# Rounded numbers of a quantised self attention, transposed in float32 with their rounding offset

### What does this kernel compute?

```python
def activation_quant(x):
    scale = 127.0 / jnp.clip(jnp.max(jnp.abs(x), axis=-1, keepdims=True), EPS_Q)
    y = jnp.clip(jnp.round(x * scale), -128, 127) / scale
    return x + jax.lax.stop_gradient(y - x)

def bitlinear(x, w, g):
    xq = activation_quant(rmsnorm(x, g))
    wq = weight_quant(w)
    return jnp.einsum('btc,oc->bto', xq, wq)

q = bitlinear(x, wq, gq)   # k and v alike, each with its own gain and weight
...
return bitlinear(y, wo, go)
```

### Which lines change?

VectorE's two passes that take `ROUND` off (`own_ints`, and the last line of `own_out_ints`) are gone, and so are their bf16 tiles. TensorE transposes the float32 numbers with the offset still in them; they need twice the PSUM space, so the third matrix goes into `bank_k`. ScalarE's copies out of PSUM add `-ROUND` as a bias. The square of the output gets a scratch tile of its own. For the first item TensorE waits until VectorE has copied the ternary weights out of `bank_k`.

```diff
@@ gpsimd, own_gains
-                after(pool, own.ints_ready, u)
+                if u >= 1:
+                    pool.wait_ge(st.tr_done, OWN_AT[u - 1] + 1)
@@ tensor
             def own_front(u, i):
-                pe.wait_ge(own.ints_ready, u + 1)
+                pe.wait_ge(own.rounded, u + 1)
                 after(pe, st.tr_copied, i)
                 after(pe, st.kb_ready, 2 * i)
-                tr = bank_tr[:, :].bitcast(BF16)
+                if u == 0:
+                    pe.wait_ge(wtr_copied[0], 1)
                 for n in range(3):
                     for k in range(KC):
-                        c = KC * n + k
-                        last = transpose(tr[:, c * P:(c + 1) * P], zi[:, n, k * P:(k + 1) * P], ident_bf[:])
+                        dst = bank_tr[:, (KC * n + k) * P:(KC * n + k + 1) * P] if n < 2 else bank_k[:, k * P:(k + 1) * P]
+                        last = transpose(dst, z[:, n, k * P:(k + 1) * P], ident[:])
                 last.then_inc(st.tr_done, 1)
...
             def own_out_transposes(u):
-                pe.wait_ge(own.oints_ready, u + 1)
+                pe.wait_ge(own.orounded, u + 1)
                 bank_p0_read()
-                tr = bank_p[0][:, 0:P].bitcast(BF16)
                 for k in range(KC):
-                    last = transpose(tr[:, k * P:(k + 1) * P], oi[:, k * P:(k + 1) * P], ident_bf[:])
+                    last = transpose(bank_p[0][:, k * P:(k + 1) * P], osq[:, k * P:(k + 1) * P], ident[:])
...
-                        pe.wait_ge(wtr_copied, 2)
+                        pe.wait_ge(wtr_copied[1], 1)
                     own_queries_keys(i + 1)
@@ vector
-            def own_ints(u):
-                dve.wait_ge(own.rounded, u + 1)
-                if u >= 1:
-                    dve.wait_ge(st.tr_done, OWN_AT[u - 1] + 1)
-
-                dve.tensor_scalar(zi[:].rearrange("p n d -> p (n d)"), z[:].rearrange("p n d -> p (n d)"),
-                                  -ROUND, 127.0, ALU.add, ALU.min).then_inc(own.ints_ready, 1)
-
             def own_square(u):
                 dve.wait_ge(st.o_ready, OWN_AT[u] + 1)
-                dve.tensor_tensor_reduce(osq[:], own_o[:], own_o[:], 1.0 / D, RMS_EPS, ALU.mult, ALU.add,
+                dve.tensor_tensor_reduce(squares[:], own_o[:], own_o[:], 1.0 / D, RMS_EPS, ALU.mult, ALU.add,
                                          small[:, u % 2, 0:1]).then_inc(own.sumsq_ready, 1)
...
+                after(dve, own.ot_done, u)
                 dve.tensor_scalar(osq[:], own_o[:], sm[:, 6:7], ROUND, ALU.mult, ALU.add).then_inc(own.orounded, 1)
-                dve.wait_ge(own.orounded, u + 1)
-                after(dve, own.ot_done, u)
-                dve.tensor_scalar(oi[:], osq[:], -ROUND, 127.0, ALU.add, ALU.min).then_inc(own.oints_ready, 1)
@@ scalar
-                copy(ziT[:].rearrange("p a b c -> p (a b c)"),
-                     bank_tr[:, :].bitcast(BF16)[:, 0:3 * D]).then_inc(st.tr_copied, 1)
+                act.activation(ziT[:, 0:2].rearrange("p a b c -> p (a b c)"), bank_tr[:, :], ACT.Identity,
+                               bias=round_col[:, 1:2])
+                act.activation(ziT[:, 2].rearrange("p b c -> p (b c)"), bank_k[:, 0:D], ACT.Identity,
+                               bias=round_col[:, 1:2]).then_inc(st.tr_copied, 1)
...
-                copy(oiT[:].rearrange("p a b -> p (a b)"),
-                     bank_p[0][:, 0:P].bitcast(BF16)).then_inc(own.ot_copied, 1)
+                act.activation(oiT[:].rearrange("p a b -> p (a b)"), bank_p[0][:, 0:D], ACT.Identity,
+                               bias=round_col[:, 1:2]).then_inc(own.ot_copied, 1)
```

More of the change, by code:

```diff
@@ L119, in __init__ @@
         self.rounded = sem(f"{name}_rounded")
-        self.ints_ready = sem(f"{name}_ints_ready")
         self.k_ready = sem(f"{name}_k_ready")
@@ L128, in __init__ @@
         self.orounded = sem(f"{name}_orounded")
-        self.oints_ready = sem(f"{name}_oints_ready")
 def program(nc, x, ctx_in, xWq, xbq, xWk, xbk, xWv, xbv, xWo, xbo, awq, awk, awv, awo,
@@ L176, in program @@
         warm = sb("warm", [P, 1])
-        round_col = sb("round_col", [P, 1])
+        round_col = sb("round_col", [P, 2])
         x_sb = sb("x_sb", [P, T, D])
@@ L208, in program @@
         z = sb("z", [P, 3, D])
-        zi = sb("zi", [P, 3, D], BF16)
         ziT = sb("ziT", [P, 3, KC, P], BF16)
@@ L218, in program @@
         small = sb("small", [P, 2, 8])
-        oi = sb("oi", [P, D], BF16)
+        squares = sb("squares", [P, D], BF16)
         oiT = sb("oiT", [P, KC, P], BF16)
@@ L296, in program @@
         wabs_ready, wtot_done, wscale_ready, wrounded = (sem(n) for n in ("wabs_ready", "wtot_done", "wscale_ready", "wrounded"))
-        wclip_ready, wtr_done, wtr_copied = sem("wclip_ready"), sem("wtr_done"), sem("wtr_copied")
+        wclip_ready, wtr_done, wtr_copied = sem("wclip_ready"), sem("wtr_done"), [sem("wtr_copied0"), sem("wtr_copied1")]
         bv_spread, bo_total, bo_folded, bo_added = (sem(n) for n in ("bv_spread", "bo_total", "bo_folded", "bo_added"))
@@ L321, in program @@
         block = stack.enter_context(nc.Block())
-        CONSTS, TABLES, HEADS_MADE = 17, 9 + LANES, 8
+        CONSTS, TABLES, HEADS_MADE = 18, 9 + LANES, 8
         @block.sync
@@ L408, in _ @@
             const(pool.memset(v_bd[S:P, :, :, :, 2 * HD + 1], 1.0))
-            const(pool.memset(round_col[:], ROUND))
+            const(pool.memset(round_col[:, 0:1], ROUND))
+            const(pool.memset(round_col[:, 1:2], -ROUND))
             const(pool.memset(ones[:], 1.0))
@@ L1108, in ternary_columns @@
                 dve.tensor_copy(wtern[:, 2 * h:2 * h + 2].rearrange("p w k d -> p (w k d)"),
-                                bank_[:, :].bitcast(BF16)).then_inc(wtr_copied, 1)
+                                bank_[:, :].bitcast(BF16)).then_inc(wtr_copied[0], 1)
             def own_factors():
@@ L1184, in step @@
                     own_residual(added)
-                if (u := item(i + 1, "own")) is not None:
-                    own_ints(u)
                 if t in (0, T - 1):
@@ L1260, in expert_norms @@
                                              ALU.mult, ALU.add).then_inc(xr_ready, 1)
-            dve.wait_ge(own.oints_ready, T)
+            dve.wait_ge(own.ot_done, T)
             expert_norms(0)
@@ L1522, in ternary_columns @@
                 copy(wtern[:, 2 * h:2 * h + 2].rearrange("p w k d -> p (w k d)"),
-                     bank_[:, :].bitcast(BF16)).then_inc(wtr_copied, 1)
+                     bank_[:, :].bitcast(BF16)).then_inc(wtr_copied[1], 1)
             def ternary_rounds(lo, hi):
@@ L1528, in ternary_rounds @@
                     v = wraw[:, w].rearrange("p k d -> p (k d)")
-                    act.activation(v, v, ACT.Identity, scale=wrecip[:, w:w + 1], bias=round_col[:]).then_inc(wrounded, 1)
+                    act.activation(v, v, ACT.Identity, scale=wrecip[:, w:w + 1], bias=round_col[:, 0:1]).then_inc(wrounded, 1)
             for n, w in enumerate((xWq, xWk, xWv, xWo)):
```

### Where does the old version spend its time?

One profiled execution on the slowest core, in us unless ns is written; L12 is line 12 of the kernel. 1 busy time (PEld: TensorE's weight loads), 2 busy tenths in 40 slices (PEclk: granted clock), 3 DMA queues, 4 the chain that ended last, 5 costly groups with the idle time before them and its releaser, 6 DMA issues.

```text
span 381.9 us, 8720 instructions
## 1 busy us (share of the span) xinstructions
PE 311.5 (82%) x2859; PEld 196.5 (51%) x2860; DVE 226.9 (59%) x548; ACT 167.4 (44%) x322; POOL 173.6 (45%) x225
## 2 busy tenths in 40 slices
PE   2888879989787876539157999999999999999980
PEld 2766557757575544318122555555555555555550
DVE  2478937787698987654774444555545555544410
ACT  2345775866757765213421333333433334443330
POOL 4026436282748633220044266665565655456411
PEclk9999999999999989555568999999999999999996
DMA  8917057195390300000164235444434445444310
GB/s 246 206 46 232 6 202 253 42 312 215 95 344 6 112 3 1 2 0 0 47 198 161 71 97 109 110 119 123 104 98 98 108 108 135 120 100 97 85 23 0
DMA packets 26104, 42.32 MB, mean 111 GB/s; under 512 B 2902, under 2 KB 20188, under 8 KB 26076
## 3 DMA queue, kind: packets, MB, share of 16 engines
q0 software_dynamic: 7680, 17.92, 19.4%
q10 hardware_dynamic: 10544, 16.78, 13.0%
q1 hardware_dynamic: 7852, 7.26, 7.0%
HBM read 37.71 MB, written 4.75 MB: 111 GB/s over the span
## 4 chain that ended last, share of the span: by engine, by line
PE 62%; DVE 21%; issue 5%; ACT 5%; DMA 2%; POOL 2%; POOLq 0%; ACTq 0%; DVEq 0%; SPq 0%
PE score_banks L936 19%; PE bank_o L959 18%; PE bank_p L599 7%; PE bank_tr L599 4%; PE bank_o L733 3%; PE score_banks L691 2%; PE bank_k L880 2%; DVE rmax L1018 2%; DVE probs L1025 2%; ACT ziT L1436 2%; DMA ctx_sb<-in_ctx 1%; DVE kb L1011 1%; PE bank_v L641 1%; DVE amax L1123 1%; DVE zi L1137 1%
## 5 line engine op out<-in xcount | busy, mean ns | idle before, releaser
L1436 ACT ACTIVATE x_sb<-w_sb 128x1024 f32 x40 | 42.3, 1059 | 111.8 <-PE bank_o L962 100.9
L936 PE MATMUL score_banks<-w_sb,wproj 128*64 x160 | 74.6, 610 | 1.3 <-DVE wproj L1379 0.8
L939 PE MATMUL score_banks<-xr,wproj 128*64 128x512 f32 x160 | 74.6, 610 | 0.0
L959 PE MATMUL bank_o<-w_sb,pT 128*64 x320 | 72.4, 379 | 0.9 <-issue 0.9
L962 PE MATMUL bank_o<-x_sb,pT 128*64 128x256 f32 x320 | 72.4, 379 | 0.0
L1365 DVE TENSOR_TENSOR probs<-score_banks,b_rows 128x512 f32<-128x512 f32 x40 | 27.7, 692 | 55.7 <-PE score_banks L939 55.7
L584 POOL DMA_INDIRECT out<-wproj,target_i x20 | 32.2, 1609 | 61.8 <-DVE wproj L1389 45.9
L959 PEld LDWEIGHTS bank_o<-w_sb,pT 128*64 128x64 f32 x320 | 43.8, 137 | 32.0 <-issue 11.9
L962 PEld LDWEIGHTS bank_o<-x_sb,pT 128*64 128x64 f32 x320 | 43.8, 137 | 0.0
L599 PE MATMUL bank_p<-ident,probs 128*128 128x128 f32 x288 | 43.7, 287 | 0.0
L936 PEld LDWEIGHTS score_banks<-w_sb,wproj 128*64 128x64 f32 x160 | 20.6, 139 | 40.2 <-issue 40.2
(11 more groups left out here) (226 smaller groups left out, 559.6 us busy)
## 6 DMA issues: line engine op xcount, KB each, us to landing
w_sb<-in_L_ffn_w ACTq DMA_DIRECT2D x15, 1024.0 KB, 7.5
rows<-xr SPq DMA_DIRECT2D x1, 1056.0 KB, 5.5
ctx_sb<-in_ctx SPq DMA_DIRECT2D x16, 64.0 KB, 3.5
w_sb<-in_L_ffn_w SPq DMA_DIRECT2D x1, 1024.0 KB, 7.5
out<-x_sb SPq DMA_DIRECT2D x1, 1024.0 KB, 7.7
x_sb<-in_x SPq DMA_DIRECT2D x1, 640.0 KB, 6.4
wproj<-rows,source_i POOLq DMA_INDIRECT x20, 2.9
b_rows<-in_L_ffn_b,slot_e_i POOLq DMA_INDIRECT x20, 4.4
```

Of the source, the lines that this page charges most:

```text
L936: pe.matmul(bank_s[half][0:BLOCK, :], xgT[:, k, 0:BLOCK], w1_sb[:, at(e, 1), k, cols].rearrange("p e f -> p (e f)"), start=(k == 0), stop= ...
L939: last = pe.matmul(bank_s[half][BLOCK:P, :], xgT[:, k, BLOCK:P], w1_lane[:, k, cols], start=(k == 0), stop=(k == KC - 1))
L959: pe.matmul(bank_o[0:BLOCK, 0:D], gT[:, c, 0:BLOCK], w2_sb[:, at(e, 1), c, :].rearrange("p e d -> p (e d)"), start=(c == 0), stop=(c == FC ...
L1436: return act.activation(dst, src, ACT.Copy)
```

### How fast was the old version?

| what | us |
|---|---|
| median of three runs | 382.51 (381.46 to 383.72) |
| the profiled execution, its own time | 383.67 |
| its span in the trace | 381.9 |
| TensorE matmuls busy | 311.5 (82%) |
| VectorE busy | 226.9 (59%) |
| GpSimd busy | 173.6 (45%) |
| ScalarE busy | 167.4 (44%) |
| chain that ended last: TensorE, VectorE, ScalarE | 62%, 21%, 5% |

### Did it help?

The kernel now needs 1.1% more time.

The change makes the kernel slower: 387.0 us median (385.31 to 388.06, four runs) against 381.99 us for the kernel before (380.59 to 383.72, four runs). The ratio is 1.0111, with a 95% interval of 1.0075 to 1.0147. The profiled execution took 388.06 us, its span in the trace is 386.3 us.

A forecast was written before the change was run, and what follows sets the result against it. The prediction took a chain of waits alternating between TensorE, ScalarE and partly VectorE to bound the self-attention items. Its terms, -4.1 + 3.8 + 0.7 - 0.6 - 0.6 = -0.8 us, gave 381.7 us, between 379.4 and 384.0.

The forecast's parts named there:

- the delay of the transposes: First self-attention item: transposes wait for VectorE's weight copy from bank_k; 0.7 us added, after VectorE gets there 0.4 us sooner.
- in its favour, in the last item: Last self-attention item, six transposes at the lower clock: less idling gives 0.6 us back.
- The way to a slower result that it named: Hidden waits don't give earlier scores, held by TensorE's order and ScalarE's copies; added time counts: 384.5 us, slower 0.16.
- the 4.1 us of waiting: TensorE's idle time for VectorE's zi: 1.9 us in four items, 1.72 in the last, 0.5 in one other.
- 0.6 twice taken off: Two gains of 0.6 us: output side without its integer pass, and less idling in the last item.
- What each item pays: All eight self-attention items: transposes plus 0.3 us, split ziT copy plus 0.17; 0.47 us each, 3.8 us in all.
- The output side: Last three items, where VectorE is the chain: integer pass gone, 0.3 us each less 0.1 for slower transposes, minus 0.6.

### Why was the prediction wrong?

The prediction was 381.7 us, a gain of 0.8 us that could hardly be seen; the kernel took 387.0 us, 1.1% more than before. With 2% as the line between same and slower this is still "same", to which the prediction gave 0.62, but it came out so with the largest term missing from the sum.

**The main cause: a short wait that let TensorE's clock fall.** The third matrix of the transposed numbers no longer fits `bank_tr` in float32 and goes through `bank_k`. For the first self-attention item that bank still holds ternary weights, so TensorE waits until VectorE has copied them, and VectorE first spends 1.22 us on the row maxima of the scores. In the profiled execution TensorE was idle 1.12 us there, and the granted clock fell from 2.4 to 1.2 GHz for 13.7 us. The pipeline's step with these transposes and the step behind it took 25.70 us in place of 20.65. Three runs pin it down. The same wait put alone into the kernel before made that kernel 1.33% slower (0.92 to 1.74%). With VectorE's copy moved ahead of its maxima, and all else of the change in place, the loss shrank to 0.19% (-0.17 to 0.56%). With the wait kept and TensorE given products that nobody reads in both long idle stretches of the step (this one and one of 1.2 to 1.6 us behind it), it was 0.24% (-0.12 to 0.60%), and the two steps took 21.42 us: 4.3 us of the 5.05 are the clock's, some 0.8 the wait's and the longer work's.

**The step that failed.** The prediction saw this wait and put it at 0.7 us, the delay of the transposes. As a delay that was nearly right: the transposes began 4.06 us after the start of their step in the kernel before (46.02 - 41.96) and 4.88 us after it with the change (45.69 - 40.81), 0.82 us more. What it left out, and so put at nothing, is what the clock does behind the wait: 4.3 us. The delay is idle time of TensorE in a step that already had gaps. The prediction used the clock only in its favour, in the last item. The Trainium skill's page "TensorE: Matmul & The Clock Gate", section "What's actually happening", has the rule: the engine runs at 1.2 or 2.4 GHz by how busy it has lately been. The rows agree: the clock is at 0.50 or 1.00, with values between only where a fall or a rise lies inside the stretch, and it fell right behind the idle stretch. The kernel before gave reason to ask, but not the answer. Behind the 1.72 us of idle time in its last item its clock was at 1.2 GHz from about 139.9 to 143.3 us; with idle stretches of 0.69 and 1.37 us in the very step in question it had kept 2.4 GHz. A fall behind the new wait was thus a rival to be given a chance and a price, and the forecast gave it neither.

**The way to a slower result that it named was another one.** It took TensorE's order and ScalarE's copies to hold the work back while all added time counts, 384.5 us. That figure doesn't follow from the forecast's own terms: without the 4.1 us of waiting, 3.8 and 0.7 us added and 0.6 twice taken off 382.5 us make 385.8. With VectorE's copy moved ahead, so that the wait is gone and all the longer work still there, the kernel took 384.04 us, 0.19% more than before (-0.17 to 0.56%). So a loss of the forecast size, 0.5%, isn't excluded, but it isn't what made the change 1.1% slower.

**What each item pays was too small.** Forecast were 0.47 us: 0.3 for transposes, 0.17 for copies. The second self-attention item, whose transposes followed TensorE's own work in both kernels, shows 0.61 us: from transposes to the key product 1.41 us before (64.92 to 66.33) and 2.02 after (68.81 to 70.83). The transposes grew from 0.51 to 0.87 us. The copies went from 0.81 to 1.06 us, since a copy that adds the offset is slower than the plain copies the forecast took for it: 0.69 and 0.47 us, against 0.60 and 0.38 for the plain float32 copies of that width. The Trainium skill's page "ScalarE: Activation LUTs", section "What ACT_TABLE_LOAD costs", gives about 93 ns for each operand of the kind that points to one value per partition; these pairs show 0.09 us.

**The waits that were to go did go, but gave back less.** The forecast took 4.1 us of waiting for VectorE out of six items and charged 3.8 us. In the last item, where TensorE had been idle 1.72 us for VectorE, the step fell from 10.09 to 8.12 us. About 1 us of this is the clock: the kernel before had a half-clock stretch there, and with the wait alone added to it this step, of the same code, ran at the whole clock in 9.13 us. The items that had waited 0.84, 0.80 and 0.54 us came out even (8.23 to 8.18, 8.20 to 8.11, 9.28 to 9.28 us). The two that hadn't waited lost 0.60 and 0.78 us, and the one that had waited 0.26 us lost 0.47. The ten steps with these seven items took 83.12 us after the change and 82.66 with the wait alone in the kernel before, both at the whole clock: 0.46 us more, where the forecast had 0.8 less for these seven items (4.1 of waiting gone, 3.3 charged).

**The output side gave nothing in the last two items.** Forecast were 0.6 us for the last three. In the last item, from the start of the scaling on VectorE to the end of ScalarE's `oiT` copy, it took 1.55 us before (163.56 to 165.11) and 1.60 after (166.91 to 168.51). The integer pass of 0.29 us is gone, but at 1.2 GHz the two transposes went from 0.40 to 0.69 us and the copy from 0.38 to 0.47. The item before it shows the same, 1.54 us before (156.55 to 158.09) and 1.61 after (159.93 to 161.54). The stretch from the last mask product to the start of the routing gained 0.24 us in all.

**What stays open.** The routing and expert part took 1.01 us longer in the profiled execution (211.92 against 210.91 us). Its work is the same in both kernels, and three further traces with the change in them have 209.76, 211.05 and 211.48 us there, so this is no more than the scatter from one execution to the next. Only the slowest of the change's four executions was traced; how long the clock was down in the others isn't known. How the 0.2% that remains without the wait divides between clock and longer work isn't settled either, as its interval includes zero.

### What carries over to other kernels?

A wait of about 1 us on TensorE is not priced by its length alone: look at the granted clock of the stretches around it and at the gaps it joins, and put the clock's price beside the sum as a rival of its own, here over 4 us. When a tile moves to another PSUM bank, ask for its first use who still reads that bank, and put that reader's copy ahead of work that can wait: here moving one copy ahead of one reduction removed the loss. Taking a pass off one engine by handing it to two others, each a little slower, wins only where the first engine was waited for longer than the others' added time: of the seven items behind the first, one gained, three came out even and three lost.

### What did the runs show of the hardware that had not been expected?

The clock came back late. After the change it was at 1.2 GHz for 13.7 us although TensorE was busy 10.0 of the 12 us from 46 to 58 us (2.79, 3.71 and 3.52). It rose at about 59.4 us, in work that had gone on without a gap since 54.48 us.

The same kernel can fall on either side from one execution to the next. With products that nobody reads in the first idle stretch alone, five executions took 382.1 to 384.4 us and five 386.5 to 387.6, with mean clocks of 0.926 or more and 0.922 or less. The kernel before shows it too: of 25 further executions, seven with a mean clock of 0.917 or less took 384.1 to 387.4 us, the nine at 0.929 took 380.7 to 383.2. Where in those executions the clock fell was not traced. The mean clock alone doesn't give the price: with VectorE's copy moved ahead, four executions at 0.920 or 0.921 took only 384.4 to 385.0 us.

A float32 transpose of 128x128 in a row costs about twice a bf16 one at the whole clock: two pairs of them start 0.22 us apart (60.53 and 60.75 us of the kernel after), 0.11 us each, while the next work after six bf16 ones started 0.35 us behind them (64.92 to 65.27 us of the kernel before), 0.06 us each. At 1.2 GHz the two output transposes in float32 took 0.69 us, against 0.39 us at 2.4 GHz.
